# The last block's experts as a stage of their own in a decoder layer on eight cores

## The diff under test

- The chain F now holds blocks 0 to 6 only. A new chain G holds the experts of block 7, with the same steps, its own semaphores and small tiles, and big tiles and banks that others leave: both score banks for gate and up, the setup bank for down, `x_in`, `probs`, `x_again` and the split tiles of self attention in SBUF.
- Eight semaphores for the closing steps of an attention (per attention and sequence) become one with eight values. The steps follow each other as before.
- All five order strings are rewritten. The M after the first F are gone (they were 28 times four transposes), G stands among the last F.

```diff
-SELF_IN, SELF_OUT, CONTEXT, CROSS_IN, CROSS_OUT, FFN, WEIGHTS, PADDING, WARM = range(9)
+SELF_IN, SELF_OUT, CONTEXT, CROSS_IN, CROSS_OUT, FFN, LAST_FFN, WEIGHTS, PADDING, WARM = range(10)
...
+def blocks_of(letter):
+    if letter in "WZM":
+        return range(1)
+    return {"F": range(NBLOCKS - 1), "G": range(NBLOCKS - 1, NBLOCKS)}.get(letter, range(NBLOCKS))
...
 TENSOR:   (the end of the string)
-        "FTSFFFSTCFSTCSFTSKDTSFDSTDFFFTSKCSFTDCFFCDSFCFFCDSFCDSCDFFCDCDFFFDFFFDCFFFXFFFXFFFCFFFCFCDFCDDCDDCFD"
-        "CDFFFCDCDFCFFCDFFFDFFFDCFFFCFFFCFFFFFFMFFFFFFMFMMMFMMMMMMMFMMFFFMMMMFFFFFFFFFMMMMMFFFFFFMFFFFFFMFFFF"
-        "FFMFMMF"),
+        "FFFSTFFFTSFDCSKDCFSTSKDFTSDTCFSCDFCFDSCDTFCSFFDCSDFFFDXCFFFXCDFFCFDFFFCDFFFDCFFFCCFFFCFFFDCFDDCDDCFD"
+        "CDCDCFDCFFFDCFCFFFFFCFFFGFFGGGFFFFGGGGGGFFFGGGFFFFGGGFGGGFGGGFFGGGFGGGFGGGFGG"),
...
+        normed[SELF_IN] = normed[LAST_FFN] = x_in
+        xT_hi[LAST_FFN], xT_lo[LAST_FFN] = xT_hi[SELF_IN], xT_lo[SELF_IN]
...
+                else:
+                    self.coef_rows = probs[0][:, :, :].rearrange("p (e s) q -> p e (s q)", e=EXPERTS)
+                    tiles = probs[1][:, :, :].rearrange("p (n s) q -> p n (s q)", s=NSEQ)
+                    self.hidden_c, self.hidden = tiles[:, 0:2, :], tiles[:, 2:4, :]
+                    self.tanh_sb, self.gated = tiles[:, 4, :], tiles[:, 5, :]
+                    self.hidden_hi, self.hidden_lo = self_qk_hi[:, 0:2, :], self_qk_lo[:, 0:2, :]
+                    self.result = x_again
+                self.gate_up_bank = gate_up_bank if z == FFN else score_bank
+                self.down_bank = down_bank if z == FFN else setup_bank
...
-        out_copied = by_sequence("out_copied")
-        out_turned = by_sequence("out_turned")
-        (inverted, divided, heads_turned, heads_hi_done, heads_lo_done, projected likewise)
+        OUT_COPIED, OUT_TURNED, INVERTED, DIVIDED, HEADS_TURNED, HEADS_HI_DONE, HEADS_LO_DONE, PROJECTED = range(1, 9)
+        out_steps = by_sequence("out_steps", PROJECTED)
...
-                    idle_bank = score_bank[0] if ffn_begun else down_bank
-                    assert last_project or not ffn_begun
+                    idle_bank = down_bank
+                    assert not ffn_begun
```

More of the change, by code:

```diff
@@ L105, in attention_chain, with ffn_chain @@
                                               "feature_lo", "project", "residual")]
-def ffn_chain():
-    steps = [(FFN, kind, 0) for kind in (
+def ffn_chain(z):
+    steps = [(z, kind, 0) for kind in (
         "moments", "rstd", "normalise", "norm_turn", "norm_hi", "norm_lo", "router", "gate", "rank", "router_exp",
@@ L114, in ffn_chain @@
         if n >= SHARED_TILES:
[L115 to L119, removed]
+            steps.append((z, "scale", n))
+        steps += [(z, "gate", n + 1)] * more + [(z, "split_hi", n), (z, "split_lo", n)]
+        steps += [(z, "up", n + 1), (z, "tanh", n + 1), (z, "product", n + 1)] * more
+        steps += [(z, "down", n)]
+    return steps + [(z, "result", 0), (z, "store", 0)]
 def self_input_chain():
@@ new lines @@
+        "DFSFCDISCDFCFDTCFCIDFFFFTIIXFFFXFTSFFFFTSCFKSDTKFSDITFSCFDCFFFSIDCFFCFDCTFDIFFFFTIIXFFFXFTSFFFFTSCFK"
+        "SDTKFSDITFSCFDCFFFSIDCFFCFDCTFDIFFFFTIIXFFFXFTSFFFFTSCFKSDTKFSDITFSCFDCFFFSIDCFFCFDCTFDIFFFFTIIFXFFX"
+        "FTSFFFFTSCFKSDTKFSDTFSCFDCFFSFDCFDFXFDXFCTCFFFFTFFFFTSFFFFTSCFKSDTFSDTFSCFDCFFSFDCFDFXFFXDCFCFFFFFDC"
+        "FFFFCFFDFCDDCDCFDCFFFFCFFFFFGFGGFGGFFGFGGFFGGFGFGGGFGGFGGFGGFGGG"),
+    VECTOR: (
+        "IWWWIIWIWIWIWIIIWIKWWKITITSITSITWSIWISITTIWTKSWKSISTXSTXISTISWISTIIISTXSTISXTXIXICDICDICDCIDIITCDIXD"
+        "STCDXCFTFSKTFKFSDFFTSDTICFDISCDISICFTSXTCXDFIDFDTIIFCXFSTIXFFSTFDCSKCFFSFKDTFCFTDICFFISDCFSISICFTTXX"
+        "DFDIFDTIIFCXFSTIXFFSTFDCSKCFFSFKDTFCFTDICFFISDCFSISICFTTXXDFDIFDTIIFCXFSTIXFFSTFDCSKCFFSFKDTFCFTDICF"
+        "FISDCFSISICFTTXXDFDIFDTIFCXFSTXFFSTFDCSKCFFSFKDTFCTFDCFFSTDSCFSXXFDXTDCXFDFTFCFSTFFSTFDCSKCFFSFKDTFC"
+        "TFDCFFSTDSCFSXXFDXCFXDFDFDCFCFCCFDFCDDCFFCFDFDFDFFCCFFCGGFGGGGFFGGFGFGGFGGFGGFG"),
@@ L224, in steps_of @@
         mine = [step for step in chain if step[1] in DONE_BY[engine]]
-        blocks = 1 if letter in "WZM" else NBLOCKS
         if letter == "M":
             mine = mine * ORDER[engine].count(letter)
-        left[letter] = iter([(*step, block) for block in range(blocks) for step in mine
+        left[letter] = iter([(*step, block) for block in blocks_of(letter) for step in mine
                              if not (step[1] in LOADS_AHEAD and block == NBLOCKS - 1)])
@@ L302, in decoder_layer @@
         minus_half = sb("minus_half", [P, NSEQ], F32)
-        NORMED = (SELF_IN, CROSS_IN, FFN)
-        tag = {SELF_IN: "self", CROSS_IN: "cross", FFN: "ffn", SELF_OUT: "selfo", CROSS_OUT: "crosso"}
+        NORMED = (SELF_IN, CROSS_IN, FFN, LAST_FFN)
+        tag = {SELF_IN: "self", CROSS_IN: "cross", FFN: "ffn", LAST_FFN: "last", SELF_OUT: "selfo", CROSS_OUT: "crosso"}
         stats = {z: sb(f"stats_{tag[z]}", [P, NSEQ, 6], F32) for z in NORMED}
@@ L312, in decoder_layer @@
         normed = {z: sb(f"normed_{tag[z]}", [P, NSEQ, D], F32) for z in (CROSS_IN, FFN)}
-        normed[SELF_IN] = x_in
-        xT_hi = {z: sb(f"xT_hi_{tag[z]}", [P, KT, T], F16) for z in NORMED}
-        xT_lo = {z: sb(f"xT_lo_{tag[z]}", [P, KT, T], F16) for z in NORMED}
+        normed[SELF_IN] = normed[LAST_FFN] = x_in
+        xT_hi = {z: sb(f"xT_hi_{tag[z]}", [P, KT, T], F16) for z in NORMED[:3]}
+        xT_lo = {z: sb(f"xT_lo_{tag[z]}", [P, KT, T], F16) for z in NORMED[:3]}
+        xT_hi[LAST_FFN], xT_lo[LAST_FFN] = xT_hi[SELF_IN], xT_lo[SELF_IN]
         wait_holder = sb("wait_holder", [P, 2 * NSEQ + len(NORMED) + 1], F32)
@@ L376, in decoder_layer, with __init__ @@
-        hidden_lo = sb("hidden_lo", [P, 2, T], F16)
-        result = sb("result", [P, NSEQ, D], F32)
+        coef_rows = sb("coef_rows", [P, EXPERTS, T], F32)
+        result = sb("result", [P, NSEQ, D], F32)
+        class Experts:
+            def __init__(self, z):
+                name = tag[z]
+                self.logits = sb(f"logits_{name}", [P, NSEQ, EXPERTS], F32)
+                self.top_logit = sb(f"top_logit_{name}", [P, NSEQ], F32)
+                self.shifted_logits = sb(f"shifted_logits_{name}", [P, NSEQ, EXPERTS], F32)
+                self.exps = sb(f"exps_{name}", [P, NSEQ, EXPERTS], F32)
+                self.exp_sum = sb(f"exp_sum_{name}", [P, NSEQ], F32)
+                self.exp_inv = sb(f"exp_inv_{name}", [P, NSEQ], F32)
+                self.router_probs = sb(f"router_probs_{name}", [P, NSEQ, EXPERTS], F32)
+                self.greater = sb(f"greater_{name}", [P, NSEQ, EXPERTS, EXPERTS], BF16)
+                self.equal = sb(f"equal_{name}", [P, NSEQ, EXPERTS, EXPERTS], BF16)
+                self.rank = sb(f"rank_{name}", [P, NSEQ, EXPERTS], F32)
+                self.coef = sb(f"coef_{name}", [P, EXPERTS, NSEQ], F32)
+                self.coefT = sb(f"coefT_{name}", [NSEQ * EXPERTS, SEQ], F32)
+                if z == FFN:
+                    self.coef_rows, self.result = coef_rows, result
+                    self.hidden_c = sb("hidden_c", [P, 2, T], F32)
+                    self.hidden = sb("hidden", [P, 2, T], F32)
+                    self.tanh_sb = sb("tanh_sb", [P, T], F32)
+                    self.gated = sb("gated", [P, T], F32)
+                    self.hidden_hi = sb("hidden_hi", [P, 2, T], F16)
+                    self.hidden_lo = sb("hidden_lo", [P, 2, T], F16)
+                else:
[7 more added lines that the diff above has]
+                self.down_bank = down_bank if z == FFN else setup_bank
+                self.coef_scratch = nc.dram_tensor(f"coef_scratch_{name}", [1, EXPERTS * T], F32,
+                                                   kind="Internal").ap()
+                self.routed = signal(f"routed_{name}")
+                self.choose_steps = signal(f"choose_steps_{name}", 11)
+                self.router_exped = signal(f"router_exped_{name}")
+                self.gate_up_done = signal(f"gate_up_done_{name}", TILES)
+                self.coef_turned = signal(f"coef_turned_{name}")
+                self.coef_copied = signal(f"coef_copied_{name}")
+                self.coef_stored = signal(f"coef_stored_{name}", 1, 16)
+                self.coef_spread = signal(f"coef_spread_{name}", 1, 16)
+                self.tanh_done = signal(f"tanh_done_{name}", TILES)
+                self.gated_done = signal(f"gated_done_{name}", TILES)
+                self.hidden_done = signal(f"hidden_done_{name}", TILES)
+                self.hidden_scaled = signal(f"hidden_scaled_{name}", EXPERTS)
+                self.hidden_hi_done = signal(f"hidden_hi_done_{name}", TILES)
+                self.hidden_lo_done = signal(f"hidden_lo_done_{name}", TILES)
+                self.down_done = signal(f"down_done_{name}", TILES)
+                self.result_done = signal(f"result_done_{name}")
```

(144 more changed lines are left out.)

193 lines of the change are left out of this document (64 added, 129 removed).

## What the kernel has to compute

```python
x = x + self_attention(_layernorm(x), W_q, W_dkv, W_uk, W_uv, W_o, ...)   # 16 heads of 16, causal, latent of 64
x = x + cross_attention(_layernorm(x), ctx, ctx, w1, w2, w3, w4, ...)     # 16 heads of 16
x = x + ffn(_layernorm(x), ...)

# ffn, h = 256:
shared_out = (silu(x @ shared_gate) * (x @ shared_up)) @ shared_down      # width 256
probs = softmax(x @ router); coef = top 2 of 8, the rest 0
for e in range(8):                                                       # all experts, width 128
    routed += coef[:, e] * ((silu(x @ experts_gate[e]) * (x @ experts_up[e])) @ experts_down[e])
return routed + shared_out
```

## Baseline

| | before |
|---|---|
| median of the timed runs | 517.26 us |
| profiled execution's own time | 518.35 us |
| its span (slowest core, 0) | 516.6 us |
| spans of the 8 cores | 510.4 to 516.6 us |
| PE busy | 464.1 us (90%) |
| DVE busy | 359.8 us (70%) |
| POOL busy | 235.1 us (46%) |
| ACT busy | 229.6 us (44%) |
| granted TensorE clock, core 0 | 0.979 |

### Its profile

The page is one execution under the profiler, slowest core; times in us unless marked ns, Lnnn a source line. Parts: engine busy times, 40 slices in busy tenths (PEclk is TensorE's granted clock), DMA queues, the critical chain, the costliest instruction groups (busy, mean ns, idle before and its releaser), DMA issues.

```text
span 516.6 us, 14220 instructions; the slowest of 8 cores (510.4 to 516.6 us)
## 1 busy us (share of the span) xinstructions
PE 464.1 (90%) x5716; PEld 411.2 (80%) x5716; DVE 359.8 (70%) x927; ACT 229.6 (44%) x494; POOL 235.1 (46%) x305
## 2 busy tenths in 40 slices
PE   7777688799999999999999999999999997888875
PEld 7667576698888989898988899988898986777764
DVE  6655878778888698869886887687568757543422
ACT  2444535255544555545554555455345543421121
POOL 9433628224247534753466337532562442153143
PEclk9997989979999999999999999999999999999999
DMA  6646541322330223121322131213011201200200
GB/s 162 190 119 162 147 120 44 76 59 62 82 122 17 52 72 126 39 55 55 124 58 58 52 106 52 62 55 103 1 32 55 83 11 43 85 0 22 83 1 20
DMA packets 43313, 37.04 MB, mean 72 GB/s; under 512 B 4848, under 2 KB 40432, under 8 KB 42224
## 3 DMA queue, kind: packets, MB, share of 16 engines
q1 hardware_dynamic: 43248, 36.14, 24.8%
HBM read 21.38 MB, written 2.16 MB: 46 GB/s over the span
## 4 chain that ended last, share of the span: by engine, by line
PE 47%; DVE 18%; POOL 11%; issue 7%; ACT 6%; DMA 5%; SPq 5%; POOLq 0%; ACTq 0%; DVEq 0%
PE gate_up_bank L1115 13%; PE down_bank L1115 7%; PE setup_bank L1115 5%; POOL hidden_c L697 4%; PE out_bank L1310 4%; POOL hidden_lo L702 3%; PE score_bank L1282 3%; PE score_bank L1284 3%; SPq L553 3%; PE score_bank L1293 3%; DVE gated L1081 2%; DVE top_score L1026 2%; PE out_bank L1115 2%; POOL probs L669 2%; DVE hidden L1091 2%
## 5 line engine op out<-in xcount | busy, mean ns | idle before, releaser
L1026 DVE TENSOR_REDUCE top_score<-score_bank 128x4 bf16<-128x512 f32 x128 | 85.3, 684 | 19.1 <-PE score_bank L1282 18.6
L702 POOL TENSOR_TENSOR hidden_lo<-hidden_c,hidden_hi 128x256 f16<-128x256 f32 x80 | 54.0, 675 | 80.5 <-ACT hidden_hi L836 80.5
L1115 PE MATMUL gate_up_bank<-xT_hi_ffn,wide_hi 128*128 128x256 f16 x320 | 87.2, 273 | 0.3 <-ACT coefT L829 0.3
L1115 PE MATMUL gate_up_bank<-xT_hi_ffn,wide_lo 128*128 128x256 f16 x320 | 87.2, 273 | 0.0
L1115 PE MATMUL gate_up_bank<-xT_lo_ffn,wide_hi 128*128 128x256 f16 x320 | 87.2, 273 | 0.0
L1081 DVE SCALAR_TENSOR_TENSOR gated<-tanh_sb,gate_up_bank 128x256 f32<-128x256 f32 x80 | 33.4, 418 | 63.9 <-ACT tanh_sb L822 63.8
L697 POOL TENSOR_TENSOR hidden_c<-hidden,coef_rows 128x256 f32<-128x256 f32 x64 | 46.8, 731 | 59.0 <-DVE hidden L1091 54.6
L801 ACT ACTIVATE probs<-score_bank 128x512 f32<-128x512 f32 x100 | 58.6, 597 | 33.0 <-PE score_bank L1293 31.0
L669 POOL TENSOR_SCALAR_AFFINE_SELECT probs<-probs 128x512 f32<-128x512 f32 x64 | 41.0, 645 | 70.2 <-ACT probs L801 70.1
L836 ACT CAST hidden_hi<-hidden_c 128x256 f16<-128x256 f32 x80 | 32.4, 405 | 73.4 <-POOL hidden_c L697 68.9
L822 ACT ACTIVATE tanh_sb<-gate_up_bank 128x256 f32<-128x256 f32 x80 | 30.7, 383 | 37.6 <-PE gate_up_bank L1115 37.6
(11 more groups left out here) (197 smaller groups left out, 1242.8 us busy)
## 6 DMA issues: line engine op xcount, KB each, us to landing
coef_rows<-coef_scratch SPq DMA_DIRECT2D x8, 1024.0 KB, 6.0
x_in<-in_x SPq DMA_DIRECT2D x8, 256.0 KB, 3.1
ctxT_in<-in_ctxT SPq DMA_DIRECT2D x16, 128.0 KB, 2.8
x_again<-in_x SPq DMA_DIRECT2D x8, 256.0 KB, 3.3
q_packed_selfo<-self_qk_hi SPq DMA_DIRECT2D x64, 32.0 KB
k_packed_selfo<-self_qk_hi SPq DMA_DIRECT2D x64, 32.0 KB
k_packed_crosso<-cross_qk_hi SPq DMA_DIRECT2D x32, 64.0 KB, 2.6
q_packed_crosso<-cross_qk_hi SPq DMA_DIRECT2D x32, 64.0 KB, 2.6
```

The source lines that it names most:

```text
L702: nc.gpsimd.tensor_tensor(hidden_lo[:, n % 2, :], hidden_c[:, n % 2, :], hidden_hi[:, n % 2, :], ALU.subtract).then_inc(hidden_lo_done.sem, 1)
L1026: nc.vector.reduce_max(top_score[s][:, heads:heads + HG], banks[0][:, :].rearrange("p (h k) -> p h k", h=HG), AX_X).then_inc(maxed[z][s].s ...
L1115: last = mm(dst, a, b, start=(n == 1 and not opened), stop=(closes and n == 3 * len(pairs)), skip_group_check=True)
```

## Timing with the edit

New time over old: 0.971, so faster.

With the change the kernel takes 503.95 us (median of 4 runs beside 4 of the kernel before at 518.15 us); the ratio is 0.971, with a 95% interval of 0.968 to 0.975.

A forecast was written before the change was run, and what follows sets the result against it. The prediction took one chain of dependent steps to bound the end; from 458.9 us, 31.7 us of tiles plus 2.5, 2, 2 and 3.2 us gave a span of 500.3 us, hence a forecast of 500 us, range 491 to 509.

The forecast's parts named there:

- one chain of dependent steps: Experts of blocks 6 and 7: block 7 is ready but waits 14.4 us for the single set of tiles.
- merged semaphores: Closing steps of an attention: merging them changes no dependence and is worth nothing.
- new strings: Rewritten order on the engines: should pull cross attention forward by 1 or 2 us.
- strongest way to a slower kernel: Seven blocks before: worse order costs 2.5 us more in each, ending at 518 us; chance of slower 0.04.
- The tail: From cross attention's end at 458.9 us to the span's end: predicted to finish at 500.3 us, 16 us sooner.
- Products: TensorE after cross attention: six tiles of F and ten of G, sixteen at 1.98 us, 31.7 us.
- Idle TensorE: Both ends of G: 2 us at its thin start and 2 us for the last tile's latency.
- Turns and router: Experts' stretch after cross attention: turns and router together put at 2.5 us.
- Result and store: End of the kernel: the 3.2 us that they take in the kernel before.
- 0.7 us above the span: Whole kernel: the time lies some 0.7 us above the span, which gives 500 us.

## Looking back

### Why the prediction was right, and where its terms were off

The prediction was 500 us, from 491 to 509; measured were 503.95 us and, on another chip, 504.51 us. Its cause was right: the experts of blocks 6 and 7 were one chain of dependent steps, in which TensorE stood or ran transposes that nobody reads, and a second set of tiles and banks lets the two run at once. Below, F stands for the experts' steps of blocks 0 to 6 and G for those of block 7.

The main cause, shown: with the changed kernel's own tiles, banks, semaphores and strings, but with all remaining steps of F ahead of those of G, it took 523.88 us; with the overlap it takes 504.2 us on the same chip. The overlap is worth 19.7 us. From block 5's result to the last result core 0 took 81.81 us before, 81.67 us in sequence, and 59.58 us with the change; the means of the eight cores are 80.7, 79.7 and 60.5 us. The kernel in sequence has the repeated transposes again, but these held no step of the chain up: in the kernel before no transpose stands in the chain of waits from 458 to 514 us, and TensorE waited 8.0 us there, in 15 waits of up to 1.6 us, for `hidden_lo`, the operand of the down products.

**The rest of the change.** The prediction held the merged semaphores worthless, and hoped for 1 or 2 us from the new strings, through a cross attention that ends sooner. It does end sooner: block 7's last residual addition began at 457.50 us before and at 453.35 us after on core 7, 4.15 us sooner (4.3 us in the mean of the eight cores). This is time borrowed from the experts: block 5's result came 4.8 us later on the same core (435.40 against 430.62 us). With the overlap, experts put off are made up behind it; in sequence the kernel with these strings took 5.4 us more than the kernel before. With the strings of before up to block 4's experts and the new ones only behind them it took 503.16 us, as fast as the change within the intervals (0.9689 to 0.9729 and 0.9693 to 0.9741). So the prediction's strongest way to a slower kernel, a new order that makes each of the seven blocks before take 2.5 us more, did not come about either.

**The tail was mis-sized.** From the end of cross attention to the end of the span the prediction gave 41.4 us (458.9 to 500.3 us); measured were 46.3 us on core 7 (453.8 to 500.1 us). Two errors nearly cancelled: attention ended sooner, and the tail was longer. That the profiled span came within 0.2 us of the predicted one is luck. The terms of the tail:

- Products: predicted 31.7 us for sixteen tiles, from 18 TensorE steps of F left when cross attention ends. The string has 20 behind G's first step alone, and the gate and up products of one more tile lay between the residual addition and that step. That is 7 gate and up products and 8 down products of F, 7 x 1.32 + 8 x 0.66 = 14.5 us, and 19.8 us of G: 34.3 us. This is the largest miss, 2.6 us.
- The clock, which the prediction left out: it gave the removed transposes no use at all. After the wait of 2.30 us for block 7's normalised input, TensorE ran at half its clock for about 3.3 us. That cost 1.3 us in this stretch: on core 2 of the same profile, whose clock stayed at 1.00, the stretch from 453.9 to 495.56 us took 41.66 us with 36.11 us of busy TensorE, against 42.90 and 37.41 us here. After the wait ahead of block 6's coefficients (1.83 us) about 3 us more ran at the low level, twelve products in 2.57 us in place of 1.32 us. That lies ahead of the stretch, and from block 5's result to block 7's last residual addition core 7 took 17.95 us and core 2 16.27 us, 1.7 us less. With 28 transposes put into the two waits the clock stayed at 1.00 on all cores in this part of the kernel. The tail was 2.0 us shorter in the mean of the cores (58.4 against 60.5 us); the kernel took 502.24 us, 2.0 us less than the change, though the intervals of the two whole times overlap.
- Idle TensorE: predicted 2 us at G's thin start and 2 us at the last tile. Measured were 2.3 us (busy 4.90 of the 7.20 us from 453.8 us on) and 2.1 us (busy 4.27 of 6.40 us up to 496.7 us), and 1.1 us between (busy 28.24 of 29.30 us), which was left out.
- Turns and router: 2.5 us predicted; the chain shows 1.11 us for the turn at the low clock (0.66 us on core 2, at full clock) and 0.30 us for the router. With the 0.45 us of the low clock counted in the term above, 1.0 us is left, so 1.5 us was too much. Result and store: 3.2 us predicted, 3.35 us measured (496.75 to 500.1 us).

These terms add up to 45.5 us (34.3 + 1.3 + 2.3 + 2.1 + 1.1 + 1.0 + 3.35). The remaining 0.8 us is busy time of TensorE that they don't name.

One more step was mis-sized: the prediction put the time 0.7 us above the span, from the median of the timed runs and the span of another execution. Within the profiled executions the time lies 1.75 us above the span before (518.35 and 516.6 us) and 1.72 us after (501.82 and 500.1 us).

These windows (busy time of PE, PEld, DVE, ACT and POOL, then the granted clock, DMA share, GB/s) are of the changed kernel on core 7, behind the end of its cross attention:

```profile
453.80:461.00 7.20, 4.90 (x39) 3.72 (x37) 3.85 (x12) 1.68 (x4) 3.44 (x5) 0.76 0.00 0
461.00:490.30 29.30, 28.24 (x253) 24.20 (x251) 14.53 (x45) 11.14 (x31) 17.01 (x26) 1.00 0.12 37
490.30:496.70 6.40, 4.27 (x36) 3.35 (x36) 1.80 (x4) 1.19 (x3) 3.33 (x5) 1.00 0.12 41
```

this one is of core 2 of the same profile, whose clock did not fall,

```profile
453.90:495.56 41.66, 36.11 (x327) 30.32 (x325) 20.28 (x60) 14.02 (x38) 23.81 (x35) 1.00 0.09 33
```

and these of the kernel before, on core 0, from the end of its cross attention to its last result:

```profile
458.90:473.00 14.10, 12.02 (x105) 9.96 (x103) 3.69 (x10) 3.37 (x9) 6.77 (x10) 1.00 0.01 1
473.00:513.40 40.40, 32.52 (x287) 27.18 (x284) 13.99 (x46) 8.45 (x23) 13.19 (x19) 1.00 0.10 33
```

From the end of cross attention to the last result TensorE was busy for 82% of the time before, and for 56% without the 14.0 us of transposes; after it is busy for 87%, and for 96% in the middle (461.0 to 490.3 us), all of it with work that is needed. There is little left to overlap except at both ends.

**The clock and the transposes.** The Trainium skill, "TensorE: Matmul & The Clock Gate", section "What's actually happening", says that TensorE's clock has two levels and that a monitor sets it by how busy the engine has been of late. The traces agree: single products of 256 columns stand 0.11 us apart at a granted clock of 1.00 and 0.21 us apart at 0.50, and in this tail the low level came only behind the two waits.

### What to carry to other kernels

When the last two blocks of a pipeline meet in one set of buffers, look for the time between the last input being ready and its first step, and price a second set by what the bounding engine has left to do in the stretch, counted from the string and not from the picture. Banks and tiles of stages that have ended are free for it. The other parts of the change brought nothing by themselves (5.4 us more than before without the overlap). Where the engine still stands for a couple of microseconds, transposes that nobody reads are worth a try: here they took 2.0 us off the tail in the mean of the cores. Look at the instruction counts and the granted clock for it, since a busy share hides a halved clock.

### What the runs showed of the hardware

The same wait does not always lower the clock. In two profiles of the changed kernel, 16 cores in all, three cores had a tail, from block 5's result to the last result, of 58.38 or 58.39 us, as short as with 28 transposes put into the waits (58.38 to 58.66 us); ten had 61.09 to 61.68 us and three lay between, at 59.47 to 60.02 us. The two waits go separately: on those three cores the clock stayed at 1.00 behind the first and fell behind the second, on the ten it fell behind both. In one profile TensorE waited 1.8 and 2.2 us on core 0 and 1.8 and 2.3 us on core 7; core 0 stayed at 1.00, while core 7 went to 0.66 over 5 us twice. What decides between them these runs don't show. For a kernel whose time is that of its slowest core the longer tail is the one to reckon with: the slowest core of either profile had it (61.35 and 61.68 us).
